# The causal mask on the diagonal block: a product after the exponential in place of a matmul before it

## The diff under test

The mask matmul goes; the scores of the diagonal block are one matmul like all others. The triangle in the constants becomes ones and zeros, and VectorE multiplies the diagonal block's exponentials by it in place, before it adds them. The weighing of a first tile waits for that product, and so does the addition that reads it.

```diff
+    s_msk = sem("diagonal_masked")
...
-            if tt == 0:
-                mm = t.matmul(pp[:, b0, :], key(ka), qs, start=True, stop=False, skip_group_check=True)
-                mm = t.matmul(pp[:, b0, :].rearrange("p (h j) -> p h j", h=4), idsb,
-                              shut.unsqueeze(1).to_broadcast([128, 4, 128]), start=False, stop=True,
-                              skip_group_check=True)
-            else:
-                mm = t.matmul(pp[:, b0, :], key(ka), qs, start=True, stop=True, skip_group_check=True)
+            mm = t.matmul(pp[:, b0, :], key(ka), qs, start=True, stop=True, skip_group_check=True)
...
+            if tt == 0:
+                t.wait_ge(s_msk, u + 1)
             t.wait_ge(s_exp, n + 1)
             ka, kb = b - 2 * tt, b - 2 * tt - 1
             mm = t.matmul(pvb, vsl[:, ka, :], ex[:, 0:512], start=(tt == 0), stop=(ka == 0), skip_group_check=True)
...
             v.wait_ge(s_exp, n + 1)
+            if tt == 0:
+                own = ex[:, 0:512].rearrange("p (h j) -> p h j", h=4)
+                v.tensor_tensor(own, own, shut.unsqueeze(1).to_broadcast([128, 4, 128]),
+                                ALU.mult).then_inc(s_msk, 1)
             if tt == min(1, full - 1) or full == 0:
+                v.wait_ge(s_msk, u + 1)
                 if u >= 2:
                     v.wait_ge(s_hl, 2 * (u - 1))
...
-    cons[:, 256:384] = np.where(at[:, None] <= at[None, :], 0.0, -30000.0).astype(BF)
+    cons[:, 256:384] = np.where(at[:, None] <= at[None, :], 1.0, 0.0).astype(BF)
```

## What the kernel has to compute

```python
scores = jnp.einsum('bskgd,btkd->bkgst', qh, kh) * scale
causal = jnp.tril(jnp.ones((Sq, Sq), dtype=bool))
scores = jnp.where(causal, scores, jnp.finfo(scores.dtype).min)
probs = jax.nn.softmax(scores, axis=-1)
attn = jnp.einsum('bkgst,btkd->bskgd', probs, vh)
...
x = x + _layernorm(_L0_attn_ref(_layernorm(x), w_qkv, w_dense))
x = x + _layernorm(_L0_ffn_ref(_layernorm(x), w12, b12, w3, b3))
```

## Where the time went without the edit

| what | before |
| --- | --- |
| time, median of 3 (lowest to highest) | 3535.91 us (3533.88 to 3537.2) |
| the profiled execution's own time | 3537.34 us |
| span of the profile, core 0, the slowest | 3535.8 us |
| spans of cores 1, 2, 3 | 3488.7, 3503.2, 3530.8 us |
| spans of cores 4, 5, 6, 7 | 3532.2, 3487.4, 3503.1, 3527.3 us |
| core 0: TensorE, VectorE, ScalarE busy | 98%, 32%, 25% |
| granted TensorE clock | 0.993 to 0.997 |
| exponentials of core 0, first and last start | 642.0 and 1491.3 us |
| exponential of a tile of 1024 columns | 1.11 us |
| VectorE, addition of 1024 columns / fold of 512 | 1.23 / 0.69 us |
| mask matmuls per core (units) | 72 on cores 0, 1, 4, 5; 56 on the others |

### Its profile

The page is one execution under the profiler, slowest core; times in us unless marked ns, Lnnn a source line. Parts: engine busy times, 40 slices in busy tenths (PEclk is TensorE's granted clock), DMA queues, the critical chain, the costliest instruction groups (busy, mean ns, idle before and its releaser), DMA issues.

```text
span 3535.8 us, 48580 instructions; the slowest of 8 cores (3487.4 to 3535.8 us)
## 1 busy us (share of the span) xinstructions
PE 3464.4 (98%) x19240; PEld 1864.7 (53%) x19240; DVE 1144.8 (32%) x1232; ACT 867.4 (25%) x1119; POOL 299.2 (8%) x432
## 2 busy tenths in 40 slices
PE   6999999999999999999999999999999999999998
PEld 3444444555555555444446666666666666444464
DVE  3256661465565656600102720000000000112126
ACT  2132221466666666600001320000000000000005
POOL 1000000112112111300001100000000000000000
PEclk9999999999999999999999999999999999999999
DMA  9833235122322123244536853333333333424348
GB/s 234 200 124 96 86 124 186 36 48 60 63 58 46 36 51 63 41 79 75 80 57 110 180 115 64 61 72 72 72 71 61 61 72 72 90 51 91 60 90 299
DMA packets 104783, 319.09 MB, mean 90 GB/s; under 512 B 30432, under 2 KB 51808, under 8 KB 83808
## 3 DMA queue, kind: packets, MB, share of 16 engines
q0 software_dynamic: 40896, 194.00, 30.8%
q1 hardware_dynamic: 63648, 121.79, 10.7%
HBM read 461.51 MB, written 48.23 MB: 144 GB/s over the span
## 4 chain that ended last, share of the span: by engine, by line
PE 93%; DMA 5%; DVE 1%; issue 1%; ACT 0%; SPq 0%; POOL 0%; DVEq 0%; ACTq 0%; POOLq 0%
PE pp L721 28%; PE pp L545 14%; PE pp L733 14%; PE pp L632 12%; PE pp L464 6%; PE pp L479 6%; PE pp L595 2%; PE pp L580 2%; PE pp L597 2%; PE pp L578 2%; DMA X2DR<-ytm 2%; PE pp L491 2%; DMA VDR<-vst 1%; DMA xs<-xb 1%; DMA wv<-wvd 0%
## 5 line engine op out<-in xcount | busy, mean ns | idle before, releaser
L721 PE MATMUL pp<-attn,slabs 128*128 128x384 bf16 x6144 | 1000.5, 326 | 0.0
L721 PEld LDWEIGHTS pp<-attn,slabs 128*128 128x128 bf16 x6144 | 600.7, 98 | 395.8
L545 PE MATMUL pp<-xto,wq 128*128 128x384 bf16 x3072 | 559.5, 326 | 0.2 <-ACT q L883 0.2
L632 PE MATMUL pp<-ring,attn 128*128 128x512 bf16 (+1 forms) x2592 | 505.5, 357 | 0.0
L908 ACT ACTIVATE pex<-pp,bsb 128x1024 bf16<-128x1024 f32 (+1 forms) x384 | 411.4, 1075 | 251.5 <-PE pp L580 205.7
L733 PE MATMUL pp<-ring,x 128*128 128x512 bf16 (+1 forms) x2268 | 442.1, 355 | 0.0
L545 PEld LDWEIGHTS pp<-xto,wq 128*128 128x128 bf16 x3072 | 299.1, 98 | 241.7 <-issue 9.6
L632 PEld LDWEIGHTS pp<-ring,attn 128*128 128x128 bf16 x2592 | 253.5, 98 | 240.3 <-issue 2.6
L733 PEld LDWEIGHTS pp<-ring,x 128*128 128x128 bf16 x2268 | 221.9, 98 | 213.9
L1146 DVE TENSOR_TENSOR acc<-acc,pex 128x1024 f32<-128x1024 f32 x232 | 285.0, 1228 | 110.1 <-ACT pex L908 105.7
L1181 DVE SCALAR_TENSOR_TENSOR x<-pp,bsb,silst 128x384 bf16<-128x384 f32 x84 | 51.9, 617 | 785.7 <-PE pp L721 785.7
(11 more groups left out here) (96 smaller groups left out, 2107.6 us busy)
## 6 DMA issues: line engine op xcount, KB each, us to landing
slabs<-wgd POOLq DMA_DIRECT2D x64, 1024.0 KB, 9.6
wq<-wqd POOLq DMA_DIRECT2D x32, 1024.0 KB, 10.0
ring<-wdd POOLq DMA_DIRECT2D x64, 512.0 KB, 7.6
ring<-w3d POOLq DMA_DIRECT2D x64, 512.0 KB, 6.8
xt<-xbt SPq DMA_DIRECT2D x24, 1024.0 KB, 7.8
xs<-xb SPq DMA_DIRECT2D x16, 1024.0 KB, 13.6
yout<-oqr SPq DMA_DIRECT2D x25, 416.0 KB, 5.3
XNO<-xnt SPq DMA_DIRECT2D x9, 1024.0 KB, 10.2
```

What stands on the lines that cost most here:

```text
L545: mm = t.matmul(pp[:, bank, 0:128 * w], wq[:, h, i, :], xto[:, lo:lo + w, 128 * i:128 * (i + 1)], start=(i == 0), stop=(i == IC - 1))
L632: return t.matmul(pp[:, bank, 0:w], attn[:, R.head(i), 128 * p:128 * (p + 1)], M.ring[:, n % NR, w * j:w * (j + 1)], start=(i == 0), stop= ...
L721: mm = t.matmul(pp[:, bank, 0:w], M.slabs[:, slab, i, :], attn[:, i, tok], start=(i == 0), stop=(i == IC - 1))
```

## On the chip

New time over old: 0.9969, so close to no change.

| what | before | after |
| --- | --- | --- |
| median of all executions compared | 3537.43 us | 3528.19 us |
| lowest | 3533.88 us | 3525.67 us |
| ratio after / before, 95% interval | | 0.9969 [0.9957, 0.9982] |
| the profiled execution's own time | 3537.34 us | 3526.31 us |
| span of cores 0 and 4, median | 3533.7, 3534.9 us | 3520.7, 3521.2 us |

The kernel is faster by 0.31%, some 11 us of 3536.

What follows compares the result with a forecast made beforehand. The prediction took TensorE to bound the attention stage on core 0, the slowest: 15.3 - 0.6 - 1 = 13.7 us, rounded down to 13, so 3535.9 - 13 gives 3523 us, range 3518 to 3532.

Steps and rivals of the forecast that it cites:

- TensorE bound the slowest cores, and each mask matmul cost 0.213 us there: Attention stage: core 0's TensorE is busy throughout 900 to 1100 us; 72 matmuls removed there save 15.3 us.
- The product costs 0.4 to 0.7 us: VectorE, attention: estimate for each added 128x512 product, from a 0.69 us addition with two bf16 inputs.
- It falls into VectorE's gap at a unit's first tile: Cores 2 and 3: the product fits where the paired addition waited 140.6 us in 31 groups for the exponential.
- In the usual step of core 0 the product has 2.0 us of slack: Core 0, attention: a tile's exponential ends at 1112.08 and its weighing starts at 1114.06, leaving 2.0 us for the product.
- In the last head of core 0 three matmuls weren't in the way (0.6 us), and the product costs 1 us: Core 0's last 15 tiles: 0.6 us of removed matmuls save nothing and stalls lose 1 us, both subtracted from 15.3 us.
- Cores 3 and 7 gain about 10 us and stay below core 0: Attention: core 3 loses 56 matmuls, 11.9 us of TensorE time, gains about 10 us and stays just below core 0.
- strongest way to a slower end: Core 3: products behind 1.9 us of additions hold TensorE 0.4 us each, 22 us against 12 saved; kernel 3542 us; slower 0.05.

## Review

### Why the forecast was right, and which step of it missed

The gain has one main cause: on cores 0 and 4, the longest before, a matmul of 0.213 us left each of 72 units, and what came in its place on TensorE was 1.0 to 1.5 us of waits in the last key head. Of the forecast 13 us the kernel got 11, because cores 3 and 7, on which TensorE now waits for the product, became the slowest.

**TensorE bound the slowest cores, and each mask matmul cost 0.213 us there: right.** On core 0 a key head has nine units, 9 x 0.213 = 1.92 us of mask matmuls, and the mean of its first seven heads went from 108.3 to 106.3 us. With 72 matmuls gone cores 0 and 4 fell from 3533.7 and 3534.9 to 3520.7 and 3521.2 us, by 13.0 and 13.7 us, where the forecast had 13. With the product on cores 0, 1, 4 and 5 alone and the matmul kept on the others, the kernel took 3530.2 us, against 3537.3 before and 3526.8 after the change.

**The product costs 0.4 to 0.7 us: right. It falls into VectorE's gap at a unit's first tile: right in part, from a misread line.** It took 0.42 us. The forecast read the 140.6 us that the paired addition of core 3 waited as gaps at 31 units. 103.2 us of them are one wait, for the first exponential of the attention. What is left is 36.9 us at 29 units of the first seven heads and 0.5 us at one unit of the last head; at the other units the addition didn't wait for an exponential, and the product found no such gap. The forecast took 0.69 us, a bf16 pair with an f32 result, as the nearest row; with a bf16 result too the same 512 columns took 0.42 us. The Trainium skill, in VectorE: DVE Perf Modes, "Mode 2×_1P — pack two bf16 into one 32-bit read", says that a two-tensor operation on dense 16-bit data makes two results in a cycle; by the section on the TRN2 errata, which measures (N + 151)/0.96 ns for an fp32 addition, half the columns would be an estimated 424 ns. The trace agrees, with medians of 419 and 424 ns.

**In the usual step of core 0 the product has 2.0 us of slack: too small, and harmless.** The forecast paired an exponential with the weighing of the tile before it. Paired with its own, it had 4.6 us (1112.08 to 1116.66). On core 3, where it mattered and no such figure was worked out, the weighing of a unit's first tile began 1.4 to 2.5 us after its exponential in ordinary heads, and 0.6 to 1.2 us at six of seven units in the last.

**In the last head of core 0 three matmuls weren't in the way (0.6 us), and the product costs 1 us: right.** With no mask at all the last head of cores 0 and 4 went from 91.4 to 90.1 us, by 1.3 of the 1.9 us of matmuls in it. With the product it took 91.7 us on core 0 and 91.1 us on core 4, so the product cost 1.5 and 1.0 us. On core 0 TensorE waited 3.0 us for it in two places, and after the longer one, 2.2 us, the granted clock was 0.50 for 6.8 us; on core 4 it stayed full.

**Cores 3 and 7 gain about 10 us and stay below core 0: this is the step that missed.** Their attention gained nothing: from first to last exponential core 3 took 949.2 us before and 950.1 us after, with 56 x 0.213 = 11.9 us of matmuls gone. They became the slowest cores, 3523.6 and 3524.8 us against 3521, and they cost the kernel some 2.5 us: it took 3526.8 us as changed and 3524.3 us with TensorE's wait for the product taken away on cores 2, 3, 6 and 7. The reason is the one that the forecast named as its strongest way to a slower end, TensorE held by a product that waits behind VectorE's additions, but not where it put it. That warning had the wait at every unit with 0.4 us; it came at 14 of 56, for up to 2.8 us. Seven of the eight key heads still gained, 120.8 to 120.1 us, where 1.5 us of matmuls left each and a kernel with no mask takes 119.3: they lost half of their gain. The last head went from 103.4 to 109.2 us, with 12.1 us of waits for the product, one at each of its seven units. Against the kernel with no mask that is 5.5 us lost in seven heads and 6.0 us in one.

**What made the last head different.** The forecast read VectorE's load as over 80% for the whole stage. In the last head of core 3 there is only half the query projection left to put between tiles (124 matmuls instead of 256), a tile takes 1.31 us instead of 1.53, and VectorE, with 1.23 us for an addition alone, is 93% busy. It falls behind, which before the change cost little, because nobody but the sums needed it soon: TensorE then waited 7.7 us for them. After the change the next weighing needs it, so at each unit's start TensorE pays for what the backlog exceeds the room, and ScalarE stands still too, as it runs out of scores (2.81 and 2.50 us at the unit of query block 6). The product starts 1.5 to 2.9 us after its exponential in the last head, against 0.1 to 1.6 us in the others. Backlog and smaller room come together in the last head; no run parts the one from the other. Some 1.3 us of that head are, by an estimate from the starts of its last matmuls, the granted clock, which was 0.50 from 1928.1 us on, after TensorE had been busy for only 4.68 of 8.10 us. The Trainium skill, in Perfetto Trace Analysis, "Optimization Strategy", says that the most-contended engine can change over time in a kernel. This trace agrees: in two neighbouring heads of core 3 before the change TensorE is busy for 99% and 91% of the time and VectorE for 83% and 93%.

**What shows that it is the wait.** With the product made at the same place of VectorE's order, but into a buffer that nobody reads, and TensorE not waiting, core 3's ordinary heads took 119.3 us and the last 104.8 us, nearly as with no mask at all (119.3 and 103.2). With the wait left and the product cut to 8 of 512 columns, the last head still took 107.8 us on core 3 and 108.6 us on core 7. In the last head of core 3 the product's work by itself costs 1.6 us and a wait for a nearly empty operation 4.5 us; both together, as changed, 6.0 us. In an ordinary head they are nothing, 0.3 us and 0.8 us, so there most of the loss needs both, the wait and the product's length. The product's work alone, 0.42 us times 56, is not what ate the gain.

**How much of the number is luck.** Cores 3 and 7 ended 3 to 4 us earlier after the change than with the matmul kept on them, though their attention was equally long. The time lies in the stages behind the attention, the forecast had no term for it, and what makes it stays open. Without it the kernel would have stood near the 3530.2 us of the run with the matmul kept there; that it came so close to 3523 us is in part this.

### What to carry to other kernels

Moving work off the bottleneck engine is two changes: a shorter queue there, and a new wait for an engine that was allowed to lag. Price the second by the backlog of the receiving engine at the moment when the result is asked for, plus the operation's length, less the room between the input and the first use, and not by the engine's mean load. Pair each input with its own use when you measure that room, look at the longest single wait before you take a sum of waits for gaps, and do it for each part of the stage in which the filling work differs, the last round above all. And do it for the second slowest core as well: when the slowest gains 13 us and stood 6 to 7 us above the next, the next one sets the time.

### What was not expected of the hardware

- An operation of 8 columns took 0.156 us where one of 512 took 0.42 us, and in the last head, as something to wait for, it was hardly cheaper: 9.8 us of waits named after it and 1.5 us more beside, against 12.1 us.
- Operations of VectorE directly behind the product changed their length: the cast of a single block on core 0 took 579 ns against 422 ns before and 420 ns with no mask, and an addition of two blocks of 512 columns on core 3 842 ns against 692 and 686 ns, and 1104 ns behind the product of 8 columns. The same addition on core 0 went the other way, 693 ns against 1010 ns before and 1225 ns with no mask. These are medians of 8 operations of each kind, and each kind weighs 1 to 3 us; the cause was not tried.
- Some waits only changed their name. Core 3's TensorE waited 7.7 us for GpSimd's split of the sums before the change, none of it in the list after, and 10.6 us again once the wait for the product was taken away: here a stop that came earlier let the later one run out unseen.
